# Denominators of the softmax from sums on GpSimd, q and k squared and scaled in PSUM, and an end in tile pairs, in an attention and routed-expert kernel on eight cores

## The chip, the cores and the metric

The kernel runs on one Trainium2 chip, on all 8 cores. Each core takes one of eight sequences and the cores do not talk to each other. The time is that of the slowest core, in microseconds of the device; lower is better.

## What is computed

For each sequence of 1024 tokens with 128 features, in fp32:

```python
xn = layernorm(layernorm(x), ln_g, ln_b)
q, k, v = xn @ Wq.T, xn @ Wk.T, xn @ Wv.T            # 2 heads of 64
q, k = rmsnorm(q, q_gamma) / 8, rmsnorm(k, k_gamma)   # per head
y = softmax(q @ k.T) @ v @ Wo.T + bo
x = x + layernorm(y)
f = layernorm(x).reshape(-1, 1024)                    # 8 tokens are one row of the experts
h = gelu(kmoe_up(f) + bias_up)                        # 64 experts, the best 2 of each row
x = x + layernorm(kmoe_down(h) + bias_down)
```

`kmoe` takes logits of a row, the two largest, their softmax, and for each chosen expert the product A @ X @ B.T with the row seen as a matrix: 32x32 to 64x64 on the way up, back to 32x32 on the way down.

## The kernel before

Each core holds its 1024 tokens as eight tiles of 128. The halves r = 0 and r = 1 are four tiles each; they are the halves of the queries in the attention, and 64 rows each for the experts. One written list, PROGRAM, gives the order of all work in words like `scores.0.4` (step, r, i). Every engine goes through the same list, takes the words that concern it, and keeps that order; semaphores do the rest. So a word's place says what stands behind it on each engine that takes part in it.

The front: `norm1` (VectorE, ScalarE), `xnT` (transposes and a copy), `qkv` (one matmul for a tile, 384 columns, copied to SBUF by ScalarE), `squares` (ScalarE squares two tiles from SBUF, VectorE sums each head), `rms` (inverse root on VectorE), `parts` (VectorE scales k, then q, of four tiles in SBUF), `kT` and `qT` (transposes; ScalarE writes the fp16 high part, VectorE the rest, klT and qlT). `keep` are matmuls of a blank tile. `tables.0.0` to `tables.0.6` are steps of VectorE for the down tables of the experts: two maxima over 2048 columns, each once both loads of its table have landed; four small steps; then for each table an fp16 rounding and the remainder. `center` takes the means off the output weights and the bias on VectorE and splits the biases on GpSimd.

The attention, for each half of the queries and each tile of keys: `scores` (six fp16 matmuls into a pair of banks, then one exponential of 128x1024 on ScalarE into one of four slots of `pT`), `values` (probabilities times v into bank 6), and for each two key tiles `den` (the ones times the probabilities, fp32, into four groups of 32 rows of bank 7: even and odd tiles, two heads). The exponential of a later tile waits until `values` and `den` have read its slot. Then `dcopy`, `ocopy` (copies), `sel` (four matmuls with a two-column tile `den_pick` that adds even and odd and turns tokens to rows), a reciprocal on VectorE, `back` (spreads the reciprocals over the heads' rows), `oT`, `wo`, `norm_y`, `norm2`, `xt`, `logits`, `top2`, `route`.

The experts, r = 0 ahead of r = 1: `gather_b`, `gather_a`, `stage1`, `stage2`, `gelu`, `cols`, `dlogits`, `dgather_b`, `dgather_a`, `dstage1`, `dstage2`, and `end`: VectorE transposes the result (i = 0), takes statistics (1), the root chain (2, 3), and the result is normalised, added and stored (4). In the last half VectorE finishes tiles 0 and 1 by itself; for tiles 2 and 3 ScalarE adds the offset first. SP issues three stores and ScalarE one.

A root chain is eight or nine small steps of VectorE, each waiting for the one before.

## Time and profile before

| | us |
|---|---|
| median of 3 runs (144.79 to 146.74) | 146.08 |
| the profiled execution | 145.59 |
| its span, slowest core (core 6); all cores | 143.7; 140.6 to 143.7 |
| TensorE busy, of the span | 111.2 (77%) |
| VectorE busy | 103.4 (72%) |
| ScalarE busy | 84.8 (59%) |
| GpSimd busy | 22.4 (16%) |

The span runs from the first to the last instruction of a core; the execution's own time is 1.9 us more. In the rows PE is TensorE's matmul, PEld its weight load, DVE VectorE, ACT ScalarE, POOL GpSimd, SPq the DMA queue of SyncE. An fp32 matmul has two records. Times in the rows of a timeline are us from the span's start, then the length of the merged pieces; in brackets stands the idle time before and who ended it.

### The profile page before, as it was taken

To read this page: it belongs to the slowest core of one execution; us is meant where nothing else is said; L and a number is where in the kernel's file an instruction comes from. 1 tells how busy PE (TensorE), PEld (TensorE's weight loads), DVE (VectorE), ACT (ScalarE), POOL (GpSimd) and SP (SyncE) were. 2 spreads that over 40 slices of the span, in tenths; PEclk is the share of its full clock that TensorE was granted. 3 is DMA by queue.
4 is the path that set the end of the run, shared out by engine and by line. 5 is a ranking of instruction groups with operands and counts; after the bars stand their busy time and mean duration, and the time that the engine had idled before them with its cause. 6 is when DMAs were issued, how large, how long until landed. Compare 5 with 4: busy or idle time off the path is not lost.

```text
span 143.7 us, 4443 instructions; the slowest of 8 cores (140.6 to 143.7 us)
## 1 busy us (share of the span) xinstructions
PE 111.2 (77%) x1857; PEld 66.8 (47%) x1857; DVE 103.4 (72%) x331; ACT 84.8 (59%) x140; POOL 22.4 (16%) x29
## 2 busy tenths in 40 slices
PE   0059587999999999999799966997999776698100
PEld 0025342332245323345666744693869755596000
DVE  0588489999952794528999879888415995997680
ACT  0442869756654454996365999979666921663310
POOL 5000000004990000860000078000000000000300
PEclk9999999999999999999999999999999999999965
DMA  2999999400000000000000000000000000000033
GB/s 77 157 305 244 214 215 220 195 5 0 0 0 0 5 0 2 0 5 0 0 7 0 5 0 0 5 5 0 5 5 0 5 0 5 7 7 5 0 73 73
DMA packets 3011, 6.63 MB, mean 46 GB/s; under 512 B 816, under 2 KB 1840, under 8 KB 2608
## 3 DMA queue, kind: packets, MB, share of 16 engines
q1 hardware_dynamic: 2256, 5.77, 17.1%
q10 hardware_dynamic: 736, 0.59, 1.7%
q8 instruction: 14, 0.23, 0.7%
q14 instruction: 5, 0.04, 0.1%
HBM read 5.84 MB, written 0.52 MB: 44 GB/s over the span
## 4 chain that ended last, share of the span: by engine, by line
PE 60%; DVE 23%; issue 7%; ACT 5%; DMA 3%; DVEq 0%; ACTq 0%
PE psum L856 11%; PE psum L844 8%; PE psum L955 5%; PE psum L868 5%; PE psum L931 4%; PE psum L1001 3%; PE psum L1016 3%; DVE early L711 3%; PE psum L825 3%; DMA xin<-in_x 3%; PE psum L943 3%; DVE ydn L734 2%; DVE late L299 2%; DVE bn L554 2%; PE psum L964 2%
## 5 line engine op out<-in xcount | busy, mean ns | idle before, releaser
L411 ACT ACTIVATE pT<-psum,shift,exp_scale 128x1024 f32<-128x1024 f32 x16 | 18.5, 1202 | 11.7 <-PE psum L844 11.7
L856 PE MATMUL psum<-pT,early 128*64 128x512 f32 x64 | 15.9, 607 | 0.7 <-ACT pT L411 0.7
L307 POOL COPY x_bd<-xt 32x256 f32<-32x256 f32 x16 | 10.8, 672 | 35.4 <-ACT xt L369 34.8
L369 ACT ACTIVATE late<-psum 64x256 f32<-64x256 f32 (+1 forms) x24 | 10.3, 454 | 5.7 <-PE psum L1001 3.4
L369 ACT ACTIVATE x_bd<-xt 32x256 f32<-32x256 f32 x16 | 10.3, 645 | 0.2
L955 PE MATMUL psum<-early,tt 64*64 64x64 f32 x256 | 9.2, 221 | 1.2 <-DVE early L711 1.2
L931 PE MATMUL psum<-up_tab,hot_up 64*128 64x512 f32 x32 | 9.5, 637 | 0.4 <-issue 0.4
L955 PEld LDWEIGHTS psum<-early,tt 64*64 64x64 f32 x256 | 8.1, 135 | 3.1 <-DVE early L711 1.8
L943 PE MATMUL psum<-early,x_bd 64*64 64x64 f32 x256 | 8.6, 220 | 1.1 <-DVE early L705 1.0
L943 PEld LDWEIGHTS psum<-early,x_bd 64*64 64x64 f32 x256 | 8.0, 135 | 2.9 <-issue 2.1
L825 PE MATMUL psum<-wqkv,xnT 128*128 128x384 f32 x16 | 7.8, 631 | 1.6 <-ACT xnT L387 1.6
L705 DVE STREAM_TRANSPOSE early<-psum 128x512 f32<-128x512 f32 x8 | 7.9, 1055 | 1.5 <-PE psum L931 1.5
L724 DVE TENSOR_TENSOR late<-psum,prob_dn 128x512 f32<-128x512 f32 x8 | 5.3, 685 | 4.9 <-PE psum L991 4.7
L818 PE MATMUL psum<-cst,xn 128*128 128x128 f32 x8 | 1.7, 350 | 8.9 <-ACT xn L383 8.9
L1001 PE MATMUL psum<-late,gel 64*64 64x64 f32 x256 | 8.4, 219 | 0.1
L781 POOL TENSOR_TENSOR ydn<-x,ydn 128x512 f32<-128x512 f32 x1 | 1.3, 1261 | 45.0 <-ACT ydn L474 45.0
L711 DVE STREAM_TRANSPOSE early<-rows_a 128x512 f32<-128x512 f32 x8 | 8.0, 1058 | 0.4 <-ACT rows_a L461 0.4
L1001 PEld LDWEIGHTS psum<-late,gel 64*64 64x64 f32 x256 | 7.8, 135 | 0.4 <-issue 0.3
L868 PE MATMUL psum<-pT,ones 128*32 128x512 f32 x64 | 7.9, 600 | 0.0
L1016 PE MATMUL psum<-late 128*32 128x32 f32 x256 | 5.1, 197 | 3.6 <-issue 2.6
L299 DVE COPY late<-psum 64x256 f32<-64x256 f32 x16 | 6.8, 427 | 1.4 <-PE psum L1001 1.1
L468 ACT ACTIVATE gel<-psum 128x512 f32<-128x512 f32 x8 | 4.8, 596 | 4.5 <-PE psum L955 3.6
(153 smaller groups left out, 231.4 us busy)
## 6 DMA issues: line engine op xcount, KB each, us to landing
late<-in_a_down SPq DMA_DIRECT2D x2, 512.0 KB, 12.8
late<-in_b_down SPq DMA_DIRECT2D x2, 512.0 KB, 16.1
wdn<-in_w_down SPq DMA_DIRECT2D x1, 1024.0 KB, 18.7
up_tab<-in_a_up SPq DMA_DIRECT2D x1, 512.0 KB, 7.7
up_tab<-in_b_up SPq DMA_DIRECT2D x1, 512.0 KB, 10.5
xin<-in_x SPq DMA_DIRECT2D x3, 128.0 KB, 4.0
wup<-in_w_up SPq DMA_DIRECT2D x1, 256.0 KB, 16.1
out<-ydn SPq DMA_DIRECT2D x2, 128.0 KB, 2.4
```

Of the source, the lines that this page charges most:

```text
L307: last = copy(x_bd[to:to + G, :, D1 * k:D1 * k + D1].rearrange("j g (a t i) -> j i a t g", a=2, t=TH)[:, i4, :, :, :], src)
L369: return A.activation(dst, src, ACT.Copy)
L411: A.activation(pT[:, n % SLOTS, :, :].rearrange("p h q -> p (h q)"), bank_pair(step, r, i), ACT.Exp, bias=shift[:, 0:1], scale=exp_scale[: ...
L711: V.transpose(up_a[:, :, 16 * i:16 * i + 16].rearrange("q g o -> q o g"), rows_a[:, i % 2, :].rearrange("q (o i) -> q o i", i=D1))\
L825: close(M(begin(step, r, i)[:, 0:3 * C], xnT[:, i * P:(i + 1) * P], wqkv[:, :], start=True, stop=True))
L844: last = M(pair[:, BANK * h:BANK * h + BANK], k[half(h), keys], q[half(h), at], start=n == 0, stop=n == 2)
L856: last = M(bank_at(O_BANK)[half(h), :], vv[:, i, DH * h:DH * h + DH], pT[:, n % SLOTS, h, :], start=i == 0, stop=i == T - 1)
L868: last = M(bank_at(DEN_BANK)[to:to + D1, :], ones[:, :], pT[:, (n + odd) % SLOTS, h, :], start=i == 0, stop=i == TH - 1)
L931: close(M(ring_bank(step, r, i + up), hot_up[r][half(up), :, :, :].rearrange("e s k g -> e (s k g)"), up_tab[table][half(up), at:at + BANK ...
L943: last = M(bank[half(tau), F1 * p:F1 * p + F1], x_bd[half(tau), g, :], up_b[half(tau), g, :], start=True, stop=True)
L955: last = M(bank[half(tau), F1 * p:F1 * p + F1], tt[half(tau), g, :], up_a[half(tau), g, :], start=False, stop=p == CHUNK - 1)
L1001: last = M(bank[half(tau), HT * p:HT * p + HT], gel[r][half(tau), g, :], dn_b[half(tau), g, :, :], start=True, stop=True)
```

## The change

- GpSimd adds the probabilities of key tiles 0, 1, 2 and of 3, 4, 5 of each half (`sum`: four additions of 128x1024 fp32 for each half, into the unused tile late0). `den` multiplies the ones with the two sums, then with tiles 6 and 7: two steps for each half instead of four. The exponentials wait for the sums that read their slot.
- `sel` transposes all 128 rows of the denominators; VectorE adds even and odd rows (a reduction from PSUM) and takes the reciprocal, one waiting for the other.
- `qkv` becomes `qk` (two tiles of 256 columns in a bank) and `vv` (four tiles of 128). For tiles 0 to 3 q and k stay in banks 0 and 1: ScalarE squares from there and `parts.0.0` scales from there into SBUF. The other copies are of 512 columns.
- The last half ends in pairs of tiles, two root chains interleaved; ScalarE adds the offset to all four tiles and VectorE does the rest in one step for each; SP and ScalarE issue two stores each.
- GpSimd waits for its own copies and bias steps. `keep` is in the list no more, and `den_pick` is gone.
- The order of the list is new.

```diff
+SUMMED = 6
+SUM_OF = (0, 0, 1, 2, 2, 3)
...
+norm1.0.0 norm1.0.1 norm1.1.0 xnT.0.0 setup.0.0 squares.0.0 qk.0.0 norm1.1.1 squares.0.1 rms.0.0 qk.0.1 vv.0.0 parts.0.0 xnT.0.1 tables.0.0 qk.0.2
+kT.0.0 qT.0.0 qk.0.3 vv.0.1 tables.0.1 squares.0.2 tables.0.2 squares.0.3 rms.0.1 scores.0.0 scores.0.1 parts.0.1 values.0.0 sum.0.0 scores.0.2
+sum.0.1 scores.0.3 center.0.0 values.0.1 values.0.2 kT.0.1 qT.0.1 values.0.3 scores.0.4 sum.0.2 scores.0.5 scores.0.6 values.0.4 sum.0.3 values.0.5
+scores.0.7 scores.1.0 values.0.6 values.0.7 den.0.0 ocopy.0.0 den.0.1 dcopy.0.0 scores.1.1 tables.0.3 sel.0.0 sum.1.0 scores.1.2 sum.1.1 back.0.0
+values.1.0 oT.0.0 wo.0.0 scores.1.3 tables.0.4 scores.1.4 norm_y.0.0 values.1.1 values.1.2 values.1.3 norm_y.0.1 norm_y.0.2 norm_y.0.3 norm2.0.0
+scores.1.5 scores.1.6 values.1.4 sum.1.2 norm2.0.1 sum.1.3 norm2.0.2 norm2.0.3 values.1.5 values.1.6 xt.0.0 scores.1.7 logits.0.0 den.1.0 tables.0.5
+den.1.1 top2.0.0 prob.0.0 route.0.0 tables.0.6 dcopy.1.0 x_bd.0.0 sel.1.0 gather_b.0.0 values.1.7 back.1.0 gather_b.0.1 ocopy.1.0 oT.1.0 gather_b.0.2
+wo.1.0 gather_b.0.3 norm_y.1.0 x_bd.0.1 norm_y.1.1 slotp.0.0 stage1.0.0 norm_y.1.2 gather_a.0.0 stage1.0.1 gather_a.0.1 norm_y.1.3 turn_a.0.0
+gather_a.0.2 turn_a.0.1 turn_a.0.2 gather_a.0.3 turn_a.0.3 norm2.1.0 stage1.0.2 stage1.0.3 stage2.0.0 stage2.0.1 norm2.1.1 stage2.0.2 gelu.0.0
+norm2.1.2 cols.0.0 gelu.0.1 norm2.1.3 gelu.0.2 xt.1.0 logits.1.0 cols.0.1 stage2.0.3 cols.0.2 top2.1.0 prob.1.0 route.1.0 slotp.1.0 gelu.0.3 cols.0.3
+x_bd.1.0 gather_b.1.0 gather_b.1.1 gather_b.1.2 x_bd.1.1 gather_b.1.3 dlogits.0.0 dlogits.0.1 dlogits.0.2 dlogits.0.3 gather_a.1.0 gather_a.1.1
+top2.0.1 turn_a.1.0 prob.0.1 gather_a.1.2 stage1.1.0 route.0.1 stage1.1.1 gather_a.1.3 stage1.1.2 turn_a.1.1 turn_a.1.2 spread.0.0 dgather_b.0.0
+dgather_b.0.1 dgather_b.0.2 dgather_b.0.3 turn_a.1.3 stage2.1.0 gelu.1.0 cols.1.0 stage2.1.1 stage1.1.3 stage2.1.2 gelu.1.1 stage2.1.3 gelu.1.2
+cols.1.1 gelu.1.3 cols.1.2 dstage1.0.0 cols.1.3 dstage1.0.1 dstage1.0.2 dstage1.0.3 dgather_a.0.0 dgather_a.0.1 dlogits.1.0 dgather_a.0.2 dlogits.1.1
+dlogits.1.2 dgather_a.0.3 dlogits.1.3 dstage2.0.0 top2.1.1 dstage2.0.1 dstage2.0.2 prob.1.1 route.1.1 spread.1.0 dstage2.0.3 end.0.0 dgather_a.1.0
+dgather_a.1.1 dgather_b.1.0 dgather_b.1.1 dgather_b.1.2 dgather_b.1.3 end.0.1 dgather_a.1.2 dgather_a.1.3 dstage1.1.0 dstage1.1.1 end.0.2 dstage1.1.2
+dstage1.1.3 dstage2.1.0 dstage2.1.1 dstage2.1.2 end.0.3 dstage2.1.3 end.0.4 end.1.0 end.1.1 end.1.4
...
+        elif _step == "qk" and _i < 2:
+            _banks = [_i]
+            CLOSED[_key] = len(CLOSED) + 1
...
+        sums = late[0][:, :].rearrange("p (s h q) -> p s h q", s=2, h=HEADS)
...
-                    emptied(copy(qkv[:, :, i, :], filled(step, r, i)[:, 0:3 * C].rearrange("p (m c) -> p m c", m=3)))
+                elif step == "qk" and i > 1:
+                    emptied(copy(qkv[:, 0:2, 2 * i:2 * i + 2, :].rearrange("p m t c -> p t m c"), filled(step, r, i).rearrange("p (t m c) -> p t m c", t=2, m=2)))
+                elif step == "vv":
+                    emptied(copy(vv[:, TH * i:TH * i + TH, :], filled(step, r, i).rearrange("p (t c) -> p t c", t=TH)))
                 elif step == "squares":
                     ts = slice(2 * i, 2 * i + 2)
-                    act.wait_ge(S["ring_by_A"], EMPTIED["qkv", 0, 2 * i + 1]["A"])
-                    A.activation(sq[:, :, ts, :], qkv[:, 0:2, ts, :], ACT.Square).then_inc(S["squares_ready"], 1)
+                    if i < 2:
+                        src = filled("qk", 0, i).rearrange("p (t m c) -> p t m c", t=2, m=2)
+                        A.activation(sq[:, :, ts, :].rearrange("p m t c -> p t m c"), src, ACT.Square).then_inc(S["squares_ready"], 1)
+                    else:
+                        act.wait_ge(S["ring_by_A"], EMPTIED["qk", 0, i]["A"])
+                        A.activation(sq[:, :, ts, :], qkv[:, 0:2, ts, :], ACT.Square).then_inc(S["squares_ready"], 1)
...
                         before = divmod(n - SLOTS, T)
                         act.wait_ge(S["pv_filled"], NTH["values", before[0], before[1]])
-                        act.wait_ge(S["den_filled"], NTH["den", before[0], before[1] // 2])
+                        if before[1] < SUMMED:
+                            act.wait_ge(S["sums_ready"], NTH["sum", before[0], SUM_OF[before[1]]])
+                        else:
+                            act.wait_ge(S["den_filled"], NTH["den", before[0], 1])
...
                 elif step == "end" and i == 4:
-                    act.wait_ge(S["end_factors"], r + 1)
                     slot = NORM_SLOT[step]
-                    for t in range(r * TH // 2, TH):
+                    for t in range(TH):
+                        act.wait_ge(S["end_factors"], 1 if r == 0 else 2 + t // 2)
                         if r == 0:
                             last = A.activation(ydn[r][:, t, :], ydn[r][:, t, :], ACT.Identity, scale=factor[:, slot, 0, t:t + 1], bias=factor[:, slot, 1, t:t + 1])
                         else:
-                            last = A.activation(x2[:, TH + t, :], x2[:, TH + t, :], ACT.Identity, bias=factor[:, slot, 1, TH + t:TH + t + 1])
-                    last.then_inc(S["end_applied"], 1)
-                    if r == 1:
-                        act.wait_ge(S["out_ready1"], 1 + TH // 2)
-                        store(act, 1, 1, slice(TH // 2, TH))
+                            A.activation(x2[:, TH + t, :], x2[:, TH + t, :], ACT.Identity, bias=factor[:, slot, 1, TH + t:TH + t + 1]).then_inc(S["end_applied"], 1)
+                    if r == 0:
+                        last.then_inc(S["end_applied"], 1)
+                    else:
+                        for part in range(2):
+                            act.wait_ge(S["out_ready1"], TH // 2 * (part + 1))
+                            store(act, 1, 1, slice(TH // 2 * part, TH // 2 * part + TH // 2))
...
                 elif step == "parts":
                     ts = slice(TH * i, TH * i + TH)
+                    if i == 0:
+                        dve.wait_ge(S["ring_filled"], CLOSED["qk", 0, 1])
                     for m in (1, 0):
-                        rows = qkv[:, m, ts, :].rearrange("p t (h d) -> p t h d", h=HEADS)
-                        V.tensor_tensor(rows, rows, rms[:, i, m, :, :].unsqueeze(3).broadcast_to([P, TH, HEADS, DH]), ALU.mult)\
+                        rows = qkv[:, m, ts, :]
+                        src = psum[:, 0:2 * BANK].rearrange("p (t m c) -> p t m c", t=TH, m=2)[:, :, m, :] if i == 0 else rows
+                        rows, src = [a.rearrange("p t (h d) -> p t h d", h=HEADS) for a in (rows, src)]
+                        V.tensor_tensor(rows, src, rms[:, i, m, :, :].unsqueeze(3).broadcast_to([P, TH, HEADS, DH]), ALU.mult)\
                             .then_inc(S["scaled_ready"], 1)
...
-                    emptied(V.reciprocal(rden[:, :, :], filled(step, r, i)[:, 0:TH * HEADS].rearrange("p (t h) -> p t h", h=HEADS)))
+                    turned = filled(step, r, i)[:, 0:BANK:D1].rearrange("p (t odd h) -> p t h odd", t=TH, odd=2)
+                    emptied(V.tensor_reduce(den_sum[:, :, :], turned, AX.X, ALU.add))
+                    dve.wait_ge(S["ring_by_D"], EMPTIED[step, r, i]["D"])
+                    V.reciprocal(rden[:, :, :], den_sum[:, :, :]).then_inc(S["rden_ready"], 1)
...
+                elif step == "end" and i == 1 and r == 1:
+                    slot, two = NORM_SLOT[step], TH // 2
+                    first, second = Count(dve, S["first_chain"]), Count(dve, S["second_chain"])
+                    def stats(link, t):
+                        link(V.bn_stats(bn[:, TH + t, :], ydn[1][:, t, :]))
+                    def aggregate(link, t):
+                        link.settle()
+                        link(V.bn_aggr(mv[:, slot, TH + t, :], bn[:, TH + t, :]))
+                        link(V.bn_aggr(mv[:, slot, TH + t + 1, :], bn[:, TH + t + 1, :]))
+                    def variance(link, t):
+                        link.settle()
+                        link(V.tensor_scalar(rv[:, t:t + two], mv[:, slot, TH + t:TH + t + two, 1], 1.0, EPS, ALU.mult, ALU.add))
+                    def scale_of(link, t):
+                        root(5, link, t, two, factor[:, slot, 0, TH + t:TH + t + two])
+                    def offset_of(link, t):
+                        link.settle()
+                        V.scalar_tensor_tensor(out=factor[:, slot, 1, TH + t:TH + t + two], in0=mv[:, slot, TH + t:TH + t + two, 0], scalar=-1.0,
+                                               in1=factor[:, slot, 0, TH + t:TH + t + two], op0=ALU.mult, op1=ALU.mult).then_inc(S["end_factors"], 1)
+                    dve.wait_ge(S["y_turned"], 2)
+                    stats(first, 0)
+                    stats(first, 1)
+                    aggregate(first, 0)
+                    stats(second, 2)
+                    variance(first, 0)
+                    stats(second, 3)
+                    root(0, first, 0, two)
+                    root(1, first, 0, two)
+                    aggregate(second, 2)
+                    root(2, first, 0, two)
+                    variance(second, 2)
+                    root(3, first, 0, two)
+                    root(0, second, 2, two)
+                    root(4, first, 0, two)
+                    root(1, second, 2, two)
+                    scale_of(first, 0)
+                    root(2, second, 2, two)
+                    offset_of(first, 0)
+                    root(3, second, 2, two)
+                    root(4, second, 2, two)
+                    scale_of(second, 2)
+                    offset_of(second, 2)
...
-                    dve.wait_ge(S["end_factors"], 2)
-                    chain.then(normalise(step, lambda t: ydn[r][:, t - TH, :], lambda t: ydn[r][:, t - TH, :], range(TH, TH + TH // 2)))
-                    V.tensor_tensor(ydn[r][:, 0:TH // 2, :], x2[:, TH:TH + TH // 2, :], ydn[r][:, 0:TH // 2, :], ALU.add).then_inc(S["out_ready1"], 1)
-                    dve.wait_ge(S["end_applied"], 2)
-                    for t in range(TH // 2, TH):
+                    for t in range(TH):
+                        dve.wait_ge(S["end_factors"], 2 + t // 2)
+                        dve.wait_ge(S["end_applied"], 2 + t)
                         V.scalar_tensor_tensor(out=ydn[r][:, t, :], in0=ydn[r][:, t, :], scalar=factor[:, NORM_SLOT[step], 0, TH + t:TH + t + 1], in1=x2[:, TH + t, :],
                                                op0=ALU.mult, op1=ALU.add).then_inc(S["out_ready1"], 1)
...
+                elif step == "sum":
+                    to, n = sums[:, i // 2, :, :], T * r + 3 * (i // 2)
+                    if r == 1 and i == 0:
+                        pool.wait_ge(S["den_filled"], NTH["den", 0, 0])
+                    pool.wait_ge(S["probs_ready"], n + 2 + i % 2)
+                    if i % 2 == 0:
+                        R.tensor_tensor(to, pT[:, n % SLOTS, :, :], pT[:, (n + 1) % SLOTS, :, :], ALU.add).then_inc(S["sums_ready"], 1)
+                    else:
+                        R.tensor_tensor(to, to, pT[:, (n + 2) % SLOTS, :, :], ALU.add).then_inc(S["sums_ready"], 1)
+                    pool.wait_ge(S["sums_ready"], NTH[step, r, i])
...
+                    pool.wait_ge(S["x_bd_by_P"], NTH[step, r, i])
...
-                elif step == "qkv":
+                elif step == "qk":
                     if i == 0:
                         pe.wait_ge(s_qkvw, 16)
-                    if i % TH == 0:
-                        emptied("xnT", 0, i // TH)
-                    close(M(begin(step, r, i)[:, 0:3 * C], xnT[:, i * P:(i + 1) * P], wqkv[:, :], start=True, stop=True))
+                    if i % 2 == 0:
+                        emptied("xnT", 0, i // 2)
+                    bank = begin(step, r, i)
+                    for t in range(2):
+                        at = P * (2 * i + t)
+                        last = M(bank[:, 2 * C * t:2 * C * t + 2 * C], xnT[:, at:at + P], wqkv[:, 0:2 * C], start=True, stop=True)
+                    close(last)
+                elif step == "vv":
+                    emptied("xnT", 0, i)
+                    bank = begin(step, r, i)
+                    for t in range(TH):
+                        at = P * (TH * i + t)
+                        last = M(bank[:, C * t:C * t + C], xnT[:, at:at + P], wqkv[:, 2 * C:], start=True, stop=True)
+                    close(last)
...
-                    n = T * r + 2 * i
-                    pe.wait_ge(S["probs_ready"], n + 2)
+                    n = T * r + SUMMED
+                    if i == 0:
+                        pe.wait_ge(S["sums_ready"], TH * (r + 1))
+                    else:
+                        pe.wait_ge(S["probs_ready"], n + 2)
                     for odd in range(2):
                         for h in range(HEADS):
                             to = D1 * (HEADS * odd + h)
-                            last = M(bank_at(DEN_BANK)[to:to + D1, :], ones[:, :], pT[:, (n + odd) % SLOTS, h, :], start=i == 0, stop=i == TH - 1)
+                            added = pT[:, (n + odd) % SLOTS, h, :] if i else sums[:, odd, h, :]
+                            last = M(bank_at(DEN_BANK)[to:to + D1, :], ones[:, :], added, start=i == 0, stop=i == 1)
                     last.then_inc(S["den_filled"], 1)
                 elif step == "sel":
                     pe.wait_ge(S["den_copied"], r + 1)
                     bank = begin(step, r, i)
                     for t in range(TH):
-                        last = M(bank[:, HEADS * t:HEADS * t + HEADS], den[:, P * t:P * t + P], den_pick[:, :], start=True, stop=True)
+                        last = nc.tensor.transpose(bank[:, P * t:P * t + P], den[:, P * t:P * t + P], ident)
                     close(last)
                 elif step == "back":
-                    emptied("sel", r, 0)
+                    pe.wait_ge(S["rden_ready"], r + 1)
```

## Rows read from the trace of the kernel before

**Rows 1.** Busy us by stretch: PE, PEld, DVE, ACT, POOL; clock, DMA

```profile
40.00:50.00 10.00, 10.00 (x89) 4.83 (x83) 4.86 (x19) 4.72 (x6) 2.82 (x4) 1.00 0.01 2
```

**Rows 2.** Groups by line: busy us, mean ns of one; idle before, releaser

```profile
L856 PE MATMUL psum<-pT,early 128*64 128x512 f32 x64 | 15.9, 607 | 0.7 <-ACT pT L411 0.7
L868 PE MATMUL psum<-pT,ones 128*32 128x512 f32 x64 | 7.9, 600 | 0.0
L874 PE MATMUL psum<-den_pick,den 128*128 128x2 f32 x16 | 2.1, 254 | 0.0
L825 PEld LDWEIGHTS psum<-wqkv,xnT 128*128 128x128 f32 x16 | 3.7, 251 | 5.1 <-issue 2.8 <-ACT xnT L387 1.7
L411 ACT ACTIVATE pT<-psum,shift,exp_scale 128x1024 f32<-128x1024 f32 x16 | 18.5, 1202 | 11.7 <-PE psum L844 11.7
L781 POOL TENSOR_TENSOR ydn<-x,ydn 128x512 f32<-128x512 f32 x1 | 1.3, 1261 | 45.0 <-ACT ydn L474 45.0
```

**Rows 3.** Timeline of TensorE (start, length): fifth scores step, first xt

```profile
32.46 0.39 PE L844 MATMUL psum<-qhT,khT 64*128 64x512 f16 x2
...
55.76 0.66 PE L900 MATMUL psum<-cst,xn 128*128 128x128 f32 x4
```

**Rows 4.** Timeline of VectorE, 19 to 33 us

```profile
19.30 1.29 DVE L650 TENSOR_TENSOR early<-early,inv_rms 128x512 f32<-128x512 f32 x2
...
22.12 0.75 DVE L659 SCALAR_TENSOR_TENSOR qlT<-psum,gcol,qhT 128x512 f16<-128x512 f32 x1
...
25.10 0.69 DVE L637 TENSOR_REDUCE ssq<-early 128x8 f32<-128x512 f32 x1
...
27.37 1.29 DVE L650 TENSOR_TENSOR early<-early,inv_rms 128x512 f32<-128x512 f32 x2
28.58 2.28 DVE L521 TENSOR_REDUCE peak<-late 128x1 f32<-128x2048 f32 x1
...
31.71 0.69 DVE L657 TENSOR_TENSOR klT<-psum,khT 128x512 f16<-128x512 f32 x1
```

**Rows 5.** Loads of the down tables: issues, us to landing, second issue alone

```profile
L345 SPq DMA_DIRECT2D late<-in_a_down x2: 701/727/753, 5.2 to 6.0; - x2
L345 SPq DMA_DIRECT2D late<-in_b_down x2: 596/648/699, 6.7 to 7.3; - x2
DMA to landing us min/median/max: 11.3/14.4/17.8
...
late<-in_a_down SPq DMA_DIRECT2D x1, 512.0 KB, 14.4
```

**Rows 6.** Timelines of GpSimd and VectorE where both work

```profile
35.61 2.55 POOL L766 TENSOR_TENSOR bias_left<-biases,bias_hi 128x224 f32<-128x224 f32 x1
...
35.34 2.35 DVE L534 SCALAR_TENSOR_TENSOR tab<-late,tab_scale,tab 64x2048 f16<-64x2048 f32 x1
...
59.06 1.31 POOL L307 COPY x_bd<-xt 32x256 f32<-32x256 f32 x2
...
59.53 0.15 DVE L594 TENSOR_TENSOR gap<-m 64x1 f32<-64x1 f32 x1
...
59.92 0.47 DVE L596 CAST idx<-i 64x2 f32<-64x2 uint32 x1
...
118.44 0.16 DVE L596 CAST idx<-i 64x2 f32<-64x2 uint32 x1
```

**Rows 7.** Timeline of VectorE: first statistics of norm_y, first reading of the router

```profile
47.38 0.89 DVE L554 BATCH_NORM_STATS2 bn<-psum 128x6 f32<-128x128 f32 x4 [1.35 <-PE psum L892]
...
58.77 0.23 DVE L590 COPY lg_odd<-psum 64x64 f32<-64x64 f32 x1 [3.32 <-PE psum L909]
```

**Rows 8.** Timelines of VectorE and TensorE: first scaled gather, first final products

```profile
109.27 0.69 DVE L724 TENSOR_TENSOR late<-psum,prob_dn 128x512 f32<-128x512 f32 x1 [4.75 <-PE psum L991]
...
117.35 1.71 PE L1016 MATMUL psum<-late 128*32 128x32 f32 x96 [1.02 <-DVE late L724]
```

**Rows 9.** Timeline of SP's queue: the last store

```profile
140.95 0.82 SPq L331 DMA_DIRECT2D out<-ydn  x1
```

69 lines of the change are left out of this document (33 added, 36 removed).

## The prediction

> **What bounds the kernel now.** I read the busy time by stretch first. Between 40 and 50 us TensorE has no gap, and ScalarE and VectorE stand at half [rows 1]: the attention stretch is bound by TensorE, the end by chains of VectorE. The groups by line price the pieces [rows 2], and the timelines of single engines show who stands behind whom. What I looked for in each: where TensorE must wait once its own work is less.
>
> **What TensorE loses and gains.** The denominators take 64 records in 7.9 us, 8 steps of 0.99 [rows 2], of which some 0.06 lie over the neighbours' ends. Four of eight steps go: 4 x 0.93 = 3.7 us. The pick of the denominators by four matmuls, 16 records in 2.1 us [rows 2], becomes four transposes in each half; four transposes took 0.66 [rows 3], so up to 2 x (1.05 - 0.66) = 0.8; I take 0.6. The q, k and v products have as many columns as before, in twice the instructions: between nothing and 0.25 of an exposed weight load [rows 2] for each of the eight more, 2.0 in all; I take nothing, as most of this lies before the point where VectorE sets the time (below). The three blank matmuls stood in gaps. The row sum, the reciprocal and the wait between them add about 0.25 on VectorE in each half, behind a scores step of 0.7 on TensorE; uncovered they would cost 0.5 in all. So 4.3 us of TensorE work go. If that were all, the time would be 145.6 - 4.3 = 141.3. The rest of this part is about what comes late instead.
>
> **The start.** Squares now come straight from PSUM, after two thirds of the columns and without a copy. So VectorE's first scaling (from 19.30 before, [rows 4]) would start over 1 us earlier and be over at about 19. But the new order puts the first table maximum (the step tables.0.0) between that scaling and the subtraction for klT, on VectorE, which takes its steps in order. Both halves of that table must have landed. The second was issued at 6.0 and took 14.4, so it landed at 20.3 [rows 5]. The maximum takes 2.28, so it ends at 22.6; klT and qlT (0.69 and 0.75) end at 24.05, against 22.87 before [rows 4]. The first scores start 1.2 us **late**, and the early start is lost. What is queued behind the wait is the whole of VectorE, and TensorE stands behind that.
>
> **The second table.** Next on VectorE is the other maximum. Its last load was issued at 7.3 and took 17.8: 25.1 [rows 5]. It ends at 27.4. Then two row sums of squares (0.69 each), the four small table steps (0.8, from 30.86 to 31.71), the root chain (1.6, from the end of a row sum at 25.79 to 27.37) and the scaling (1.29) [rows 4], whose k part ends at 31.9 and whose q part at 32.5; four centering steps, some 1.1 together, now stand ahead of the second klT, which ends at 34.4. Before, this scaling began at 27.37 and klT at 31.71, and the fifth scores step at 32.46 [rows 3]. So the fifth scores step moves to 34.45: **+2.0**. TensorE has nothing else by then but one values step. On other cores the tables land up to 2.5 us earlier and VectorE reaches them earlier too; since the slowest core counts, I keep these numbers of the slowest.
>
> **GpSimd's sums.** An addition of 128x512 took 1.26 us on GpSimd [rows 2]. With twice the elements it takes 2.5 at most; part of each instruction is fixed, and I estimate 2.35 for one sum of 128x1024, 18.8 for eight. For themselves they fit: the sum of tiles 3 and 4 must be done before the eighth exponential, 2.9 us after the fifth one ends, and the last sum of the half ends 0.3 us before the ones need it. But GpSimd and VectorE hinder each other. An addition of 224 elements, by its length some 0.55, took 2.55 and ended half a microsecond after VectorE's 2.35 us table step did. The other way round, a cast of two elements took 0.16 alone and 0.47 while GpSimd copied, and ended as that copy ended; an addition of two single elements inside such a copy took its normal 0.15 [rows 6]. I take from it that some small VectorE steps wait for the GpSimd instruction under way, which lasted 0.65 then and will last 2.35 now.
> In the first half the first two sums run at about 27.4 to 29.7 and 29.8 to 32.1, straight after the second and third exponential (1.2 us each, [rows 2]). The root chain wants to start at 29.65. Its first two steps are of the kind that waited. One gets in, the other waits to 32.1: **+2.2**, between 0 (no such wait) and 3.8 (the small table steps at 28.1 wait too).
> In the second half the table step of 2.35 us is now ahead of the first statistics, and the second sum waits for it, then stands in the way of the root chain by 1.0; the third sum can catch the chain again for 2.35. I take **+1.0**, between 0 and 3.3, since other VectorE work has slipped between GpSimd's instructions in the rows.
> The Trainium skill (SBUF - State Buffer, Who interferes with whom) says more: a VectorE instruction with two SBUF inputs also takes the shared pair against a GpSimd one that reads SBUF, and whoever comes first keeps it for the whole instruction. The single-element addition of the rows did not wait, so the trace does not bear the first part out on VectorE's side; by that rule every step of the chains can be caught, and the upper ends above would be the likelier ones.
>
> **From the fifth scores step to the routing.** From there to the first output projection TensorE has seven scores steps (4.9), five values steps (4.7; 0.94 each from 15.9 us for 16 tiles, [rows 2]), two denominators (1.85), transposes, broadcast and projection (2.75) and 0.6 of waiting for an exponential: 14.9, as before, though one scores step more is in it. After it VectorE sets the pace: its table step ends 1.5 after the projection, then the two norm chains, 8.1 us from the 47.38 of their start [rows 7]. This is +3.5 there; the removed denominators and the steps done ahead bring the router's maximum to about 60.9 against 58.77 [rows 7]. The last table step (2.35) stands ahead of the second reciprocal, and the transposes of the gathered rows end at 71.0 instead of 69.6. So the +2.0 has become +1.4: **-0.6**. Here are the 4.3 us of TensorE: used up by waiting for VectorE.
>
> **The experts.** VectorE waits 4.75 us until 109.27 for the first scaled gather [rows 8], with copies queued behind it that have long been ready. In the new order three of four copies stand before it, one down-projection step goes from TensorE's line ahead of the up-projection, and the gathers come after it. ScalarE's last copy comes 1.4 earlier for the same reason, and the first final products start at 116.1 instead of 117.35 [rows 8]: **-1.2**, between 0 (if the moved step is late instead) and -2.4, twice that, if the half that follows gains as much. The rest of the new order I cost at nothing, plus or minus 0.5.
>
> **The end.** In pairs the first factors come no earlier than now, the last ones 0.6 later, since 9 more small steps are issued; but the last store is no longer the third in SP's queue, issued at 140.95 [rows 9]. I get 140.6: **-0.4**, between 0 and -0.8. ScalarE queues two stores itself, with nothing behind them.
>
> **The sum**, against the profiled execution of 145.6 (span 143.7 and 1.9 around it): 145.6 + 2.0 + 2.2 + 1.0 - 0.6 - 1.2 - 0.4 = **148.6 us**. The median of the runs is 0.5 above that execution; I do not add this. A kernel like this is measured to about 2%, or 2.9 us: 143.2 to 149.0.
>
> **Rivals.**
> (1) No port waits on the path. Against: the two-element cast. For: the single-element addition, and a walk that piles wait on wait tends to overstate. Time: 148.6 - 3.2 = 145.4.
> (2) Faster: TensorE stays the bound. The table waits would have to be absorbed up to the first projection, because the loads land 2 us earlier or the copies run ahead further than I allow. Then the 4.3 us count in full, less the 1.2 at the first scores: 145.6 - 4.3 + 1.2 - 0.4 = 142.1. It decides at the fifth scores step: at 32.5 or before, this one holds. Against it: the table loads of this trace.
> (3) Much slower: GpSimd's eight sums catch both root chains in each half, for 3.8 and 3.3: 148.6 + 1.6 + 2.3 = 152.5, and TensorE's clock could fall in a gap of 5 us. It decides if the second norm chain ends more than 6 us after its old 55.45.
> (4) The change does not do what it says: if GpSimd's sums took 4 us instead of 2.35, the eighth exponential and the ones would wait, 1 to 3 us in each half: near (3), and counted with it.
>
> **Chances.** Forecast (146.5 to 150) 0.38; rival 1 (143.2 to 146.5) 0.22; rival 2 0.22; rivals 3 and 4 (above 150) 0.18. The forecast's own range crosses 149.0 about in the middle: slower by over 2% is 0.18 + 0.20 = 0.38, faster 0.22, within 2% 0.40. The range 142.4 to 151.6 leaves out the far parts of 2 and 3.
>
> **What would show it.** Right: table maxima on VectorE that wait for a DMA at about 20 and 25 us; the fifth scores step at 34 or later with TensorE idle before it; small steps of the root chain that last 1 to 2.4 us while GpSimd adds; GpSimd additions of 2.3 to 2.5 us. Wrong: the fifth scores step at 32.5, root chains of their old length, or a GpSimd addition far from 2.35. The forecast as a whole fails if the new order hides the table maxima, which lie in the one place where I see no cover.

## The result and the profile after

| | before | after |
|---|---|---|
| median of 4 runs | 145.7 us | 156.4 us (154.6 to 156.8) |
| ratio, 95% interval | | 1.067, 1.050 to 1.085 |
| span of core 0 in the profiled execution | 141.0 | 149.9 |
| TensorE, VectorE, ScalarE, GpSimd busy, slowest core (of after: core 2, at the lower clock) | 111.2, 103.4, 84.8, 22.4 | 120.8, 109.3, 83.8, 38.0 |

The change makes the kernel 7% slower; the forecast was 148.6, the range ended at 151.6. In the profiled execution of after, cores 2 and 3 were granted a lower clock than the others to the end, as the rows of its cores show, so I read core 0; 154.6 us, of the one execution in which this happened on no core, stands for after in differences below, and of the other kernels' executions those within 1.5% of the fastest count. As 154.6 is a single value, a difference of less than 1 us from it means nothing.

```profile
core 0: 149.9 us, clock 0.933
...
core 2: 154.7 us, clock 0.829
```

The front, VectorE of core 2 (start, length, idle before and who ended it). It answers to [rows 4]:

```profile
17.58 1.29 DVE L684 TENSOR_TENSOR early<-psum,inv_rms 128x512 f32<-128x512 f32 x2
19.19 2.29 DVE L538 TENSOR_REDUCE peak<-late 128x1 f32<-128x2048 f32 x1 [0.32 <-DMA late<-in_a_down]
...
22.12 0.74 DVE L693 SCALAR_TENSOR_TENSOR qlT<-psum,gcol,qhT 128x512 f16<-128x512 f32 x1
25.14 2.29 DVE L538 TENSOR_REDUCE peak<-late 128x1 f32<-128x2048 f32 x1 [2.28 <-DMA late<-in_b_down]
...
28.07 0.58 DVE L540 TENSOR_SCALAR peak<-peak 128x2 f32<-128x2 f32 x1
...
28.89 2.19 DVE L542 TENSOR_SCALAR unscale<-bits 128x2 f32<-128x2 f32 x1
```

The scaling from PSUM starts at 17.6 instead of 19.3, and the first table maximum follows at 19.2, so klT and qlT end at 22.9, as on the slowest core before. (Against the same core before, the first klT ends 0.9 us later on core 2, 1.1 on core 0 and 2.7 on core 4, where the maximum began at 20.92 after 2.31 us of waiting for its load.) The second maximum waits 2.3 us for its load. Then come two steps of two elements, 0.58 and 2.19 long, where 0.17 is normal. Core 0 shows what stands beside them, on VectorE and on GpSimd:

```profile
26.28 1.73 DVE L540 TENSOR_SCALAR peak<-peak 128x2 f32<-128x2 f32 x1
...
28.25 2.19 DVE L542 TENSOR_SCALAR unscale<-bits 128x2 f32<-128x2 f32 x1
```

```profile
25.62 2.36 POOL L862 TENSOR_TENSOR late<-pT 128x1024 f32<-128x1024 f32 x1 [23.09 <-ACT pT L428]
28.06 2.35 POOL L864 TENSOR_TENSOR late<-late,pT 128x1024 f32<-128x1024 f32 x1
...
52.37 4.30 POOL L864 TENSOR_TENSOR late<-late,pT 128x1024 f32<-128x1024 f32 x1
56.75 2.35 POOL L862 TENSOR_TENSOR late<-pT 128x1024 f32<-128x1024 f32 x1
59.26 2.35 POOL L864 TENSOR_TENSOR late<-late,pT 128x1024 f32<-128x1024 f32 x1 [0.15 <-ACT pT L428]
```

The long small steps end at 28.01 and 30.44, within 0.03 us of the ends of GpSimd's two sums (27.98, 30.41). Below, such a step is called held. On cores 1, 3 and 4 the first sum holds one of the table steps (1.92 to 2.37 us) and the second the first step of the root chain (1.60 to 1.67). The second half does the same to the root chain, VectorE of core 0:

```profile
51.67 2.77 DVE L551 SCALAR_TENSOR_TENSOR tab<-late,tab_scale,tab 64x2048 f16<-64x2048 f32 x1
54.47 0.89 DVE L584 BATCH_NORM_STATS2 bn<-psum 128x6 f32<-128x128 f32 x4
...
55.81 0.89 DVE L594 TENSOR_SCALAR rv<-mv 128x4 f32<-128x4 f32 x1
56.81 2.32 DVE L559 TENSOR_SCALAR rs<-rv 128x4 int32<-128x4 int32 x1
59.16 0.16 DVE L561 SCALAR_TENSOR_TENSOR rt<-rs 128x4 f32<-128x4 f32 x1
59.36 2.28 DVE L563 TENSOR_TENSOR rt<-rt,rv 128x4 f32<-128x4 f32 x1
```

The statistics (54.47) run at their own length under the sum of 52.37 to 56.67. The step rv is held to that sum's end, rs to the end of the next (59.10), one step starts in the 0.16 us between two sums, and rt is held to 61.61. The other way round, the sum at 52.37 took 4.30 us: it could not start while the table step of 51.67 to 54.44 ran. TensorE of core 0 behind it:

```profile
58.36 2.98 PE L961 MATMUL psum<-pT,early 128*64 128x512 f32 x12
67.72 1.12 PE L1009 MATMUL psum<-cst,xn 128*128 128x128 f32 x4 [6.38 <-DVE xn L607]
...
70.16 1.12 PE L1018 MATMUL psum<-wup,xt 128*64 128x64 f32 x16
```

Busy time and granted clock (the third number from the end) of the two stretches with the gaps:

```profile
30.00:35.00 5.00, 1.23 (x6) 1.23 (x7) 4.51 (x16) 0.08 (x1) 0.41 (x1) 0.60 0.01 3
...
66.00:70.00 4.00, 2.28 (x10) 0.99 (x10) 2.75 (x8) 0.60 (x1) 0.40 (x1) 0.50 0.00 0
```

The transposes ahead of the routing wait 6.4 us, and what follows runs at a granted clock of 0.50 (1.2 of 2.4 GHz): four transposes take 1.12 us, against 0.66 in [rows 3]. The same happened after an idle 4.9 us ahead of the second k transposes: from 33.8 to 37.5 the granted clock was 0.50.

### The profile page after: what moved, and what is told of

Same layout as the page of the kernel before. It is cut to its first block, busy times and chain, and to the rows that moved or that the text cites. A ratio compares the mean times of both kernels' runs of the same rounds, so it can differ in the third digit from the quotient of the medians.

```text
span 154.7 us, 4429 instructions; the slowest of 8 cores (149.3 to 154.7 us)
## 1 busy us (share of the span) xinstructions
PE 120.8 (78%) x1830; PEld 75.7 (49%) x1830; DVE 109.3 (71%) x340; ACT 83.8 (54%) x138; POOL 38.0 (25%) x37
## 4 chain that ended last, share of the span: by engine, by line
PE 57%; DVE 20%; DMA 12%; SPq 4%; issue 3%; ACT 2%; ACTq 0%; DVEq 0%
DMA late<-in_b_down 12%; PE psum L1040 6%; PE psum L1052 6%; PE psum L1110 6%; PE psum L1064 6%; PE psum L961 5%; PE psum L949 4%; PE psum L977 3%; PE psum L1125 3%; PE psum L1073 3%; DVE rt L563 2%; PE psum L1056 2%; PE psum L1057 2%; PE psum L1090 2%; DVE tab L551 2%
## 5 line engine op out<-in xcount | busy, mean ns | idle before, releaser
L961 PE MATMUL psum<-pT,early 128*64 128x512 f32 x64 | 18.5, 701 | 0.7 <-ACT pT L428 0.7
L862 POOL TENSOR_TENSOR late<-pT 128x1024 f32<-128x1024 f32 x4 | 9.4, 2356 | 30.8 <-ACT pT L428 30.8
L864 POOL TENSOR_TENSOR late<-late,pT 128x1024 f32<-128x1024 f32 x4 | 11.3, 2837 | 1.8 <-ACT pT L428 1.6
L1052 PEld LDWEIGHTS psum<-early,x_bd 64*64 64x64 f32 x256 | 9.1, 152 | 3.1 <-issue 1.2
L1064 PE MATMUL psum<-early,tt 64*64 64x64 f32 x256 | 10.4, 240 | 0.0
L1064 PEld LDWEIGHTS psum<-early,tt 64*64 64x64 f32 x256 | 9.2, 152 | 2.2 <-issue 1.1
L1052 PE MATMUL psum<-early,x_bd 64*64 64x64 f32 x256 | 9.8, 239 | 0.2 <-DVE early L742 0.2
L1110 PEld LDWEIGHTS psum<-late,gel 64*64 64x64 f32 x256 | 8.8, 152 | 1.3 <-ACT late L377 0.9
L961 PEld LDWEIGHTS psum<-pT,early 128*64 128x64 f32 x64 | 4.2, 150 | 9.7 <-issue 7.4
L949 PE MATMUL psum<-qhT,khT 64*128 64x512 f16 x32 | 6.6, 410 | 2.4 <-DVE qlT L693 1.6
```

The lines of the kernel that those rows point to most:

```text
L862: R.tensor_tensor(to, pT[:, n % SLOTS, :, :], pT[:, (n + 1) % SLOTS, :, :], ALU.add).then_inc(S["sums_ready"], 1)
L864: R.tensor_tensor(to, to, pT[:, (n + 2) % SLOTS, :, :], ALU.add).then_inc(S["sums_ready"], 1)
L949: last = M(pair[:, BANK * h:BANK * h + BANK], k[half(h), keys], q[half(h), at], start=n == 0, stop=n == 2)
L961: last = M(bank_at(O_BANK)[half(h), :], vv[:, i, DH * h:DH * h + DH], pT[:, n % SLOTS, h, :], start=i == 0, stop=i == T - 1)
L1052: last = M(bank[half(tau), F1 * p:F1 * p + F1], x_bd[half(tau), g, :], up_b[half(tau), g, :], start=True, stop=True)
L1064: last = M(bank[half(tau), F1 * p:F1 * p + F1], tt[half(tau), g, :], up_a[half(tau), g, :], start=False, stop=p == CHUNK - 1)
```

## The experiments

Three explanations were set against each other. The port theory: GpSimd's sums hold small VectorE steps. The table theory: VectorE waits for the loads of the down tables, whose maxima now stand ahead of work that TensorE needs. The order theory: the new list is slow for some other reason.

Marks of core 0 in us from the span's start, from the VectorE and TensorE timelines of the profiled executions; the reciprocal and the routing reads are given by their start; the last column is the median time (of after the 154.6 named above):

| kernel | second klT ends | first routing read | second reciprocal | last routing read | last matmul ends | span | time |
|---|---|---|---|---|---|---|---|
| before | 30.8 | 57.1 | 62.0 | 115.6 | 131.5 | 141.0 | 145.5 |
| after | 36.2 | 71.4 | 77.1 | 126.8 | 141.0 | 149.9 | 154.6 |
| no_sums | 33.2 | 60.1 | 65.9 | 115.6 | 130.3 | 139.3 | 143.2 |
| no_sums_tables | 30.6 | 57.5 | 63.2 | 113.0 | 127.1 | 136.1 | 138.6 |
| sums_clear | 30.2 | 58.8 | 64.6 | 114.3 | 130.2 | 139.0 | 142.4 |

**The sums taken out (no_sums).**

```diff
-sum.0.0 ... sum.1.3      (all eight words; the exponentials don't wait for them)
-added = pT[:, (n + odd) % SLOTS, h, :] if i else sums[:, odd, h, :]
+added = pT[:, (n + odd) % SLOTS, h, :] if i else sq[:, 0, TH * odd:TH * odd + TH, :].rearrange("p t c -> p (t c)")
```

> The changed kernel with GpSimd's eight sums left out; the first step of the ones takes 1024 columns of the squares in their place, so the denominators lack key tiles 0 to 5 and mean nothing, and every other instruction stays. Port theory (the sums hold up VectorE's small steps): the small table steps fall from about 0.6 and 2.2 us to 0.17 each, the steps of 2.3 us in the second half's root chains to 0.2, together 2.4 + 4 to 5 us less, and the gaps on TensorE shrink with them: 147 to 150 us. Table theory (VectorE waits for the down tables' loads, and that alone makes the change slow): the fifth scores step stays at 37 or later and the time stays above 153. Order theory (the new list is at fault by itself): above 153 too, with the half clock in it.

Measured: 143.2 us, ratio to before 0.984 (0.979 to 0.988). That is 11.4 below after, more than the port theory gave, and below before. VectorE of core 0, the steps that were held:

```profile
24.20 2.29 DVE L534 TENSOR_REDUCE peak<-late 128x1 f32<-128x2048 f32 x1 [1.55 <-DMA late<-in_b_down]
...
27.52 0.17 DVE L538 TENSOR_SCALAR unscale<-bits 128x2 f32<-128x2 f32 x1
...
51.26 0.17 DVE L555 TENSOR_SCALAR rs<-rv 128x4 int32<-128x4 int32 x1
...
51.66 0.16 DVE L559 TENSOR_TENSOR rt<-rt,rv 128x4 f32<-128x4 f32 x1
```

All are 0.16 or 0.17 now; the maximum still waits 1.55 for its load. In after, no exponential and no step of the ones waited for a sum on any core, so it is not the sums' own length that went. The router is read 11.3 us earlier than in after, and the rows close this sum: 3.0 up to klT (3.6 of held table steps and 0.3 of slower transposes, less 0.8 by which core 0's table landed earlier in after), 1.4 from there to the first reciprocal (49.3 - 36.2 against 44.9 - 33.2: values and scores at the lower clock), 5.4 held in the second half (0.42 + 0.72 + 2.15 + 2.12), and 1.5 between the transposes and the routing read (67.72 to 71.39 against 57.92 to 60.10).

**The hold by itself (hold).** A program of its own: GpSimd adds 1024 columns again and again, VectorE runs each form twice, the second time while an addition is under way.

> The disputed cost by itself: GpSimd adds two tiles of 1024 fp32 columns seventeen times in a row, and VectorE runs sixteen forms of instruction, each twice, once straight after the start of an addition has been passed by a row sum of 512 columns. It computes nothing of the reference. My reading at the prediction (steps with one SBUF input wait, steps with two do not): the scale and offset of two elements and the reciprocal last up to 2.3 us, and the products and sums of two SBUF tiles their own 0.15 to 0.2. The rule cited with the prediction (both take the shared pair): the two-input forms last up to 2.3 as well, the single-element addition among them unless its size exempts it. Both: row sums, and additions with one input in PSUM, keep their own length.

```profile
11.89 1.62 DVE L209 TENSOR_SCALAR o<-sm 128x2 f32<-128x2 f32 x1
...
14.46 1.47 DVE L210 SCALAR_TENSOR_TENSOR o<-sm 128x4 f32<-128x4 f32 x1
...
19.30 1.47 DVE L212 TENSOR_TENSOR o<-sm 128x1 f32<-128x1 f32 x1
...
21.86 0.29 DVE L213 TENSOR_TENSOR wide<-psum,res 128x128 f32<-128x128 f32 x1
...
28.88 0.18 DVE L216 BATCH_NORM_AGGREGATE mv<-bn 128x2 f32<-128x6 f32 x1
...
36.11 0.20 DVE L219 RECIPROCAL o<-sm 128x8 f32<-128x8 f32 x1
...
38.53 1.62 DVE L220 COPY o<-sm 128x2 f32<-128x2 f32 x1
```

The rows are the second of each pair. The addition beside the first one runs from 11.14 to 13.48, and the step ends at 13.51. Held: scale and offset of two elements 1.62, a product of two SBUF tiles 1.47, the single-element addition 1.47, a copy of two elements 1.62. Not held: an addition with one input in PSUM 0.29, the merging of statistics 0.18, the reciprocal 0.20, and row sums. So my reading was wrong for two-input steps, and also for the reciprocal. The rule in the Trainium skill (SBUF - State Buffer, Who interferes with whom) that a step with two SBUF inputs takes the pair shared with GpSimd, and that whoever comes first keeps it for the whole instruction, is what these rows show.

**The halves apart (sums_first, sums_second).** As no_sums, but with the sums of one half kept.

> The changed kernel with GpSimd's four sums of the first half and without the four of the second (the second half's first step of the ones takes the squares, so its denominators mean nothing). Port theory: the steps of 2.3 us in the second half's norm chains and TensorE's gap of 6.4 us ahead of the routing's transposes go, the first half's 0.6 to 2.2 us waits stay: 143.2 plus 3 to 4, or 146 to 147.5. If instead the first half's sums do most of the harm: 150 or more. If the harm is not where the sums run but in GpSimd's load as a whole: in the middle, near 149.

> The mirror image of the kernel with the first half's sums alone: the four sums of the second half kept, the first half's left out (its first step of the ones takes the squares, so its denominators mean nothing). If the halves' costs add: 154.6 less the first half's 4.2 to 5.4, so 149 to 150.5, and the second half alone costs 6 to 7 over the 143.2 of the kernel without sums. If they do not add (the later half is only caught because the first made it late): 146 to 148.

Measured: 148.6 with the first half's (147.4 to 149.1; ratio 1.019, 1.013 to 1.026), 150.3 with the second half's (1.032, 1.023 to 1.040). Over 143.2 that is 5.4 (4.2 to 5.8) and 7.1, together 12.5 against 11.4: within this spread the halves add. The first half's share is above what I expected.

**The sums cut in two (sums_halved).** Each sum is two instructions, one for each head:

```diff
-R.tensor_tensor(to, pT[:, n % SLOTS, :, :], pT[:, (n + 1) % SLOTS, :, :], ALU.add).then_inc(...)
+R.tensor_tensor(to[:, 0, :], pT[:, n % SLOTS, 0, :], pT[:, (n + 1) % SLOTS, 0, :], ALU.add)
+R.tensor_tensor(to[:, 1, :], pT[:, n % SLOTS, 1, :], pT[:, (n + 1) % SLOTS, 1, :], ALU.add).then_inc(...)
```

> The changed kernel with each sum in two instructions of 512 columns, one for each head: the same bytes in pieces of about 1.25 us. If a held step waits for the one GpSimd instruction that is under way: each wait is at most 1.25 instead of 2.35, a chain meets as many waits or one or two more, and the time falls by 2 to 5 us, to 150 to 152.5. If every step of a chain is caught by the next piece as long as GpSimd has sums queued: within 1 of 154.6.

Measured 154.1 (153.5 to 155.6), ratio 1.056 (1.052 to 1.059): nothing gained that can be told from 154.6. The norm chain of core 1:

```profile
57.41 1.24 DVE L559 TENSOR_SCALAR rs<-rv 128x4 int32<-128x4 int32 x1
58.67 1.19 DVE L561 SCALAR_TENSOR_TENSOR rt<-rs 128x4 f32<-128x4 f32 x1
59.90 0.16 DVE L563 TENSOR_TENSOR rt<-rt,rv 128x4 f32<-128x4 f32 x1
60.10 1.13 DVE L565 SCALAR_TENSOR_TENSOR ra<-rt 128x4 f32<-128x4 f32 x1
```

Five holds of 1.0 to 1.24 (three of them in these rows) took the place of three: the chain is held as long as GpSimd has sums queued, in pieces of 2.35 as of 1.27 us.

**Where the tables stand (tables_later, no_sums_tables, sums_tables).** Only words of the list move.

> The changed kernel with three words moved back: the first table maximum behind the first q transposes, the second maximum and the small table steps behind the second scaling. Table theory: the wait of 1.1 to 2.3 us for the last load and the small table steps leave the path to the fifth scores step, which starts at 33 to 34 instead of 37 to 38, and the time falls by 4 to 5, to 151 to 152. Port theory: the small table steps only move, the root chain before them now meets a sum, and the time falls by 2 at most, to 154 or more.

> The kernel without sums (same wrong denominators), and with the first table maximum behind the first q transposes, the centering, the second maximum and the small table steps behind the second q transposes. Table theory: with the sums gone the tables' loads are what makes the fifth scores step late; it moves from 33.5 to 36.5 to about 30.5 to 32, and the time falls by 1.5 to 2.5 from 143.2, to 140.7 to 141.7. If TensorE is the bound again by then: the time stays at 143 as its work is the same and only the place of the gap changes.

> The changed kernel with all its sums and only the tables placed as in the two kernels above. Fourth corner of sums and tables (154.6 with both, 143.2 without sums, 138.6 without sums and with the tables behind). If the two causes add: 154.6 - 4.6 = 150. Port theory in detail: the root chain of the second scaling now comes at 24.5, where the first sums run, and is held once or twice by up to 2.3 us, so the tables' gain is partly lost and it stays at 149 to 152.

| | sums in | sums out |
|---|---|---|
| tables as in the change | 154.6 | 143.2 |
| tables behind | 152.1 (1.046, 1.043 to 1.049) | 138.6 (0.952, 0.949 to 0.955) |

The tables' place costs 4.6 us without sums and 2.5 with them; the sums cost 11.4 and 13.4. On core 0 the span shrinks by only 3.2 without sums; the rest lies in the spread of the cores. The second klT ends between 31.6 and 36.4, by when each core's table lands, with the tables as in the change, and between 30.4 and 31.2 with the tables behind, and the time is that of the slowest core. tables_later gave 153.9 (1.059, 1.053 to 1.065), hardly a gain, against my 151 to 152. Its root chain moved to where the first sums run (VectorE, core 3):

```profile
25.36 2.22 DVE L563 SCALAR_TENSOR_TENSOR ra<-rt 128x16 f32<-128x16 f32 x1
...
27.69 2.30 DVE L566 SCALAR_TENSOR_TENSOR ra<-ra,rs 128x16 f32<-128x16 f32 x1
...
32.50 2.28 DVE L536 TENSOR_REDUCE peak<-late 128x1 f32<-128x2048 f32 x1
```

Two steps are held for 2.2 and 2.3, and the second maximum (32.50) now stands ahead of klT itself. In no_sums_tables the gain was larger than the table theory's upper figure (140.7).

**The clock (gap_filled, gaps_full).** Blank matmuls in front of TensorE's two gaps, `keep.2.12` and `keep.2.8`, then `keep.2.18` and `keep.2.26`.

> The changed kernel with 12 blank matmuls of 512 columns ahead of the second k transposes and 8 ahead of the routing's transposes, in TensorE's two gaps. Clock theory (the granted clock fell to half because TensorE stood idle): the transposes take 1.1 instead of 2.0 us and the values step before the fifth scores step 1.1 instead of 2.0, and the time falls by 2 to 4, to 153 to 154. If the clock falls whatever stands in the gap, or what is lost there is hidden, the time stays within 1 of 156.4 or grows by the blank matmuls that do not fit.

> The changed kernel with 18 blank matmuls of 512 columns ahead of the second k transposes and 26 ahead of the routing's transposes, which fill both gaps of TensorE (4.9 and 6.4 us) almost whole. Clock theory: the transposes, one scores step and the logits run at the full clock, 0.5 + 0.9 us less at the first gap and 1.5 less at the second; the router's maximum comes 2 to 3 us earlier and the time falls to 151.5 to 153. If other waits take that up, as with 12 and 8 blank matmuls: the router comes earlier, but the time stays within 1 of 154.6.

Measured 153.9 and 156.0 in two executions (ratio 1.065, 1.055 to 1.075) and 154.5 (1.060, 1.054 to 1.067): no gain from either. With 12 and 8 blank matmuls, core 5 still stood idle for 2.2 us ahead of the first transposes, which took 1.25 as with full gaps, and for 4.5 ahead of the second, which took 1.08, against 1.12 in after. TensorE of core 5 with full gaps, and what it waited for from 100 us on, beside the same view of after and of before on core 0:

```profile
66.88 0.66 PE L1007 MATMUL psum<-cst,xn 128*128 128x128 f32 x4 [0.66 <-DVE xn L605]
...
68.27 0.69 PE L1016 MATMUL psum<-wup,xt 128*64 128x64 f32 x16
```

```profile
PE psum L1123 <- issue: 1.7, 2, 0.9
PE psum L1098 <- issue: 1.3, 1, 1.3
```

```profile
PE psum L1100 <- issue: 0.5, 1, 0.5
...
PE psum L1110 <- issue: 0.2, 1, 0.2
```

```profile
PE psum L1016 <- issue: 1.8, 2, 0.9
PE psum L991 <- issue: 1.2, 1, 1.2
```

The clock theory holds as far as it goes: transposes 0.66, logits 0.69, and the router is read 2.3 us earlier than on core 0 of after (69.1, with klT at 36.2 in both). But in the experts TensorE waits 3.0 us for nothing that the profile shows, where after has 0.7 (and before 3.0), and the last matmul ends at 140.8 against 141.0. What these waits are was not tested. They go with the number of TensorE's instructions: from 100 us on, cores 0, 3, 5 and 7 show 0.2 to 1.3 us of them in the nine kernels with 1830 matmul records, after among them, and 1.8 to 3.9 in the five with 1850 to 1874, before, gap_filled and gaps_full among them. So the blank matmuls may themselves have brought in what took their gain back.

**The old order (old_order), and nothing left out (four_ones).**

> The changed kernel's code with the list of the kernel before, in the new words: qk and vv where the pairs of qkv stood, the sums where the ones stood for the same tiles, the two steps of the ones where the last two stood, tables and blank matmuls in their old places. Order theory: at most 146, as the list alone made it slow. Port theory: the sums still meet the small steps and the root chains, so 149 to 153. Table theory: the table maxima no longer wait on VectorE ahead of the keys' remainder, the fifth scores step starts near 33, and the time is 150 or less; the second half's chains still hold steps of over 2 us.

> The changed kernel with the ones in four steps a half as before and no sums, nothing left out: two of the steps in TensorE's gap ahead of the second k transposes, one just ahead of its gap before the routing. Port theory: no step of VectorE is held, and TensorE has 3.7 us of work more than in the kernel without sums, at least 1.9 of it in gaps: 143.2 to 145, no slower than before. If the new order or the squares from PSUM carried a cost of their own: above 146.

old_order took 165.9 (1.140, 1.135 to 1.145), slower than any forecast: in the old list the sums of tiles 3 to 5 stand behind GpSimd's bias steps and start at 47.7 us, and TensorE waits 6.1 us for them (core 1). It is no clean test of the order. four_ones took 145.1 once and 147.6 to 148.7 three times, against 145.7 of before, and so leaves open whether the new code has a cost of its own. four_tables below settles it: with the same code, and the new list but for the table steps, the centering and the denominators, it is no slower than before.

**Sums where nothing is held (four_tables, sums_clear, sums_clear_both).** four_tables is four_ones with the tables behind. sums_clear sums in the first half only, and holds GpSimd back:

```diff
+if i == 0:
+    pool.wait_ge(S["scaled_ready"], 4)
-center.0.0            (ahead of the second k transposes)
+center.0.0            (behind sum.0.3)
```

> The kernel with the ones in four steps a half and no sums, nothing left out, and with the table steps placed as in the kernel that had no sums and its tables behind: first maximum behind the first q transposes, the centering, second maximum and small steps behind the second q transposes. Port and table theories together: 138.6 of that kernel plus 1.9 to 3.7 for the four steps of the ones that no longer all find a gap on TensorE: 140 to 142, faster than both kernels. If the ones took their place in gaps only: 139.

> The same table places; GpSimd's sums in the first half only, held until VectorE has done the second scaling, so that they meet no root chain, and the bias steps of GpSimd behind them; the second half's ones in four steps. Nothing left out. Port theory: the sums' harm comes from what they meet, not from their number, so here they cost nothing and save two steps of the ones, 1.9 us: 1 to 2 us below the kernel with four steps in both halves. If GpSimd's load itself did the harm, or the sums come too late for the exponentials: at or above that kernel.

> Nothing left out. Tables behind, the first half's sums held until the second scaling is done, and in the second half one sum ahead of the norm chains and three held until both are over (its sixth values step goes behind the logits, two table steps go later). Port theory: no chain is held, but the seventh and eighth exponentials now wait for the held sums until 57 and 59.5, and TensorE waits with them: 143 to 146, behind the kernel that sums in the first half alone (142.4), far ahead of 154.6. If there is room for them after all: 141 or less. If their number is what hurts: 150.

Measured: four_tables 144.1 (0.990, 0.988 to 0.993), above my 140 to 142: four steps of the ones more cost 5.5 over no_sums_tables, not 3.7. On core 0 the router is read 3.6 later, as expected, and 1.8 more are lost behind it, where TensorE's unexplained waits are 2.8 us (1862 matmul records) against 0.8 (1830). **sums_clear 142.4 (0.978, 0.975 to 0.981)**, 1.7 below four_tables as expected, and the fastest version that leaves nothing out. VectorE and GpSimd of core 0:

```profile
29.52 0.69 DVE L691 TENSOR_TENSOR klT<-psum,khT 128x512 f16<-128x512 f32 x1 [2.32 <-ACT khT L375]
...
33.09 1.85 DVE L540 TENSOR_SCALAR peak<-peak 128x2 f32<-128x2 f32 x1
...
35.18 2.21 DVE L542 TENSOR_SCALAR unscale<-bits 128x2 f32<-128x2 f32 x1
```

```profile
32.56 2.36 POOL L862 TENSOR_TENSOR late<-pT 128x1024 f32<-128x1024 f32 x1 [0.44 <-ACT pT L428]
35.00 2.37 POOL L864 TENSOR_TENSOR late<-late,pT 128x1024 f32<-128x1024 f32 x1
```

The small table steps are still held, 1.85 and 2.21, but klT is done by then and nobody waits for them. sums_clear_both took 146.7 (1.008, 1.006 to 1.011), at the upper edge of what I expected: its seventh exponential waits 6.7 us for the held sum (core 3, ScalarE, below). This list leaves no free place for three sums in the second half.

```profile
59.02 1.21 ACT L426 ACTIVATE pT<-psum,shift,exp_scale 128x1024 f32<-128x1024 f32 x1 [6.70 <-POOL late L866]
```

## Why the prediction was wrong

It gave slower 0.38 and faster 0.22, and put the size at a third of what came (3.0 us against 9.1). On core 0 the router is read 14.3 us later than before (forecast 4.6), 4.8 are won back up to the last matmul (forecast 1.2) and 0.6 at the end (0.4): 8.9, the difference of the spans. Step by step, core 0 unless said:

- **Start, "1.2 us late": right mechanism, and its size differs from core to core.** On core 2 the halves of the first table were there at 19.2, not at 20.3 (the rows used add to 20.4), and the first scores started at 22.96, as on the slowest core before. On core 0 the first klT ended 1.1 later than before, and on core 4 the first scores started at 24.7. In no_sums core 5 got its table later still and started at 26.1.
- **Second table, +2.0: right mechanism, at the low side.** Without sums klT ends 2.4 later than before on core 0 and 4.0 later between the slowest cores (36.4 on core 5 against the 32.4 of [rows 4]), and moving the tables gave 4.6 us of time. The first maximum waited too, for up to 3.5 us (no_sums, core 3).
- **First-half port wait, +2.2: undersized.** Right that the first two sums hold VectorE. They began at 25.6 and not at 27.4, so each held a step, on five cores both of them table steps, while on cores 1, 3 and 4 the second held the root chain, as forecast. Held 3.6, and 1.7 more for the lower clock after the gap; in time 5.4 (sums_first).
- **Second-half port waits, +1.0, bounds 0 to 3.3: the step that failed.** 5.4 us held and 1.5 at half clock; in time 7.1 (sums_second). The bound took one second catch as the most; three sums queued one behind the other hold three steps. Behind it lies the reading of [rows 6]: a single row of 0.15, inside a GpSimd copy, was taken as a law for all two-input steps. That addition began at 59.53, only 0.16 us before the copy (59.06 to 59.69) ended. The same addition 25 us later, in the same trace (core 6), met a like copy near its start:

```profile
84.98 0.31 DVE L594 TENSOR_TENSOR gap<-m 64x1 f32<-64x1 f32 x1
```

```profile
84.82 0.62 POOL L307 COPY x_bd<-xt 32x256 f32<-32x256 f32 x1
```

  Here it took 0.31, twice its length, and was done 0.15 before the copy ended; the first one had begun when such a wait is already over. Beside a sum it took 0.99 and ended with the sum (sums_clear_both, core 3), and an addition of one element took 1.47 (hold). So no row is left that shows two-input steps exempt, and where the prediction says that the trace does not bear this out, it read one row where the trace held two.
- **GpSimd's sums, 2.35 each: right**, 2.356 on average; those of [rows 2] scaled well. Only that VectorE can hold GpSimd (4.30) had no term.
- **Half clock: not priced.** I had named a gap of 5 us in rival 3 and left it without a number. It cost 3.2 up to the routing (0.3, 1.4 and 1.5), and gaps_full shows the mechanism; whether the end would be earlier without it stays open, as other waits took its place.
- **From the fifth scores step to the routing, -0.6: wrong sign, small.** In no_sums the 2.4 at klT are 3.0 at the routing. The 4.3 us of TensorE work were a miscount: two of the four removed steps of the ones had run from 28.8 to 30.8 in the kernel before, while klT was being made, and had cost nothing.
- **Experts, -1.2, bound -2.4: too small.** From the routing read to the last matmul after takes 69.6 us and before 74.4, so -4.8; 2.3 of it are TensorE's unexplained waits, 0.7 instead of 3.0 us, the rest was not taken apart.
- **The end, -0.4: right.** From the last matmul to the end of the span 8.9 against 9.5.

Rival 3 had the mechanism ("decides if the second norm chain ends more than 6 us after its old 55.45": it ended at 67.7), at 152.5 still too low. Without the sums the time is near that of rival 2 (143.2 against 142.1), but by luck: its sign, a fifth scores step at 32.5 or before, does not show there (33.3 on core 0, and klT alone ends at 36.4 on core 5).
